# Slot tables of an expert router: the axis order of two matmul operands in SBUF

### What is the reference?

```python
probs = jax.nn.softmax(logits, axis=-1)
top_p, top_idx = jax.lax.top_k(probs, TOP_K)
...
h = jax.nn.gelu(jnp.einsum('end,edh->enh', xe, W1) + b1[:, None, :], approximate=False)
y = jnp.einsum('enh,ehd->end', h, W2) + b2[:, None, :]
y_tok = jnp.transpose(y, (1, 0, 2))
sel = jnp.take_along_axis(y_tok, top_idx[:, :, None], axis=1)
out = (weights[:, :, None] * sel).sum(axis=1)
```

### Which lines change?

Both operands are stored with the pick column as the outer axis, `[PC, P]` and `[PC, 2 * ST]`. TensorE then reads 128 and 210 neighbouring elements for each product. VectorE and ScalarE keep their order of work, through a rearranged view of the same buffers: the pick column is still innermost, so that neighbouring written elements now lie 128 elements apart in the places and 210 apart in the tokens. `pc_tile` and `pc_digits`, which are only read and written by VectorE and ScalarE, stay as they were. No instruction is added or taken away.

```diff
-        pc_at = [grid(BIG, 896 * (1 + s), P, PC, BF16) for s in range(2)]
+        pc_at = [grid(BIG, 896 * (1 + s), PC, P, BF16) for s in range(2)]
+        pc_at_by_place = [a.rearrange("p c n -> p n c") for a in pc_at]
         pc_tile = [grid(BIG, 2688 + 736 * s, ST, PC, BF16) for s in range(2)]
-        pc_tokens = [grid(W1A, R0 + 8 * NE + 1472 * s, 2 * ST, PC, BF16) for s in range(2)]
+        pc_tokens = [grid(W1A, R0 + 8 * NE + 1472 * s, PC, 2 * ST, BF16) for s in range(2)]
+        pc_by_slot = [a.rearrange("p c n -> p n c") for a in pc_tokens]
...
                 when(dve, tk_v, pc_used, g - 1)
-                tt(pc_at[s], pc_digits, cols(slot_at, P), ALU.is_equal)
+                tt(pc_at_by_place[s], pc_digits, cols(slot_at, P), ALU.is_equal)
                 tt(pc_tile[s], pc_digits[:, 0:ST, :], cols(slot_tile, ST), ALU.is_equal)
                 dve.drain()
                 dve.sem_inc(pc_ready, 1)
-                tt(pc_tokens[s][:, 0:ST, :], pc_tile[s], cols(pick_col, ST), ALU.mult)
+                tt(pc_by_slot[s][:, 0:ST, :], pc_tile[s], cols(pick_col, ST), ALU.mult)
...
-                cp(pc_tokens[g % 2][:, ST:2 * ST, :], pc_tile[g % 2], scale=row_1).then_inc(pc_rows, 1)
+                cp(pc_by_slot[g % 2][:, ST:2 * ST, :], pc_tile[g % 2], scale=row_1).then_inc(pc_rows, 1)
...
                 for c in range(PC):
-                    last = mm(B[5][:, 0:2 * ST], pc_at[g % 2][:, :, c], pc_tokens[g % 2][:, :, c], start=False, stop=False)
+                    last = mm(B[5][:, 0:2 * ST], pc_at[g % 2][:, c, :], pc_tokens[g % 2][:, c, :], start=False, stop=False)
```

### Where does the old version spend its time?

One profiled execution on the slowest core, in us unless ns is written; L12 is line 12 of the kernel. 1 busy time (PEld: TensorE's weight loads), 2 busy tenths in 40 slices (PEclk: granted clock), 3 DMA queues, 4 the chain that ended last, 5 costly groups with the idle time before them and its releaser, 6 DMA issues.

```text
span 2376.8 us, 50764 instructions
## 1 busy us (share of the span) xinstructions
PE 2121.1 (89%) x11974; PEld 1685.4 (71%) x11975; DVE 1228.3 (52%) x2165; ACT 1154.7 (49%) x2830; POOL 1366.4 (57%) x1380
## 2 busy tenths in 40 slices
PE   2999887889988888888989996689999999999997
PEld 1666555766666666666666674348999999999997
DVE  8998996555655655565655667442222222222221
ACT  3564335666666666666666665822322233222332
POOL 3424774777777777777777773014444544444443
PEclk9999888999999999999999999859999999999999
DMA  4000005333333333333333342647666666666663
GB/s 153 1 9 20 5 4 160 104 106 104 105 105 105 106 104 106 104 106 104 106 104 103 104 123 83 223 152 210 181 186 181 177 180 181 187 180 177 179 181 76
DMA packets 135355, 290.30 MB, mean 122 GB/s; under 512 B 28452, under 2 KB 76768, under 8 KB 135171
## 3 DMA queue, kind: packets, MB, share of 16 engines
q0 software_dynamic: 68736, 140.65, 23.6%
q1 hardware_dynamic: 66563, 149.00, 19.2%
HBM read 253.61 MB, written 34.37 MB: 121 GB/s over the span
## 4 chain that ended last, share of the span: by engine, by line
PE 54%; DVEq 12%; DVE 11%; issue 11%; POOL 9%; DMA 2%; ACT 0%; POOLq 0%; SPq 0%; ACTq 0%
PE B L1502 16%; PE B L1606 16%; PE B L1615 15%; POOL edge_rows L503 5%; DVE ACC L562 5%; POOL BIG L516 4%; DVEq L899 4%; DVEq L891 2%; DVEq L731 2%; PE B L1475 2%; PE B L1575 2%; DVE W2A L562 1%; DVE BIG L562 1%; DVEq L898 1%; PE B L1594 1%
## 5 line engine op out<-in xcount | busy, mean ns | idle before, releaser
L516 POOL DMA_INDIRECT BIG<-table,W2A x848 | 801.7, 945 | 279.1 <-issue 226.6
L562 DVE TENSOR_TENSOR ACC<-ACC,B 128x512 f32 x848 | 582.9, 687 | 397.2 <-PE B L1502 290.9
L1171 ACT ACTIVATE BIG<-B,SMALL 128x128 f32<-128x128 f32 (+1 forms) x889 | 250.4, 387 | 531.4 <-PE B L1606 531.4
L1502 PE MATMUL B<-BIG,W2A 128*128 128x256 f32 x1696 | 418.2, 390 | 74.9 <-DVE ACC L562 60.0
L1502 PE MATMUL B<-BIG 128*128 128x256 f32 x1696 | 415.7, 389 | 36.9 <-DVE ACC L562 19.2
L1502 PEld LDWEIGHTS B<-BIG,W2A 128*128 128x128 f32 x1696 | 290.6, 189 | 178.8 <-issue 153.1
L1502 PEld LDWEIGHTS B<-BIG 128*128 128x128 f32 x1696 | 298.6, 190 | 145.8 <-issue 105.1
L1606 PEld LDWEIGHTS B<-BIG,W1A 128*128 128x128 f32 x3360 | 393.4, 193 | 10.1 <-DVE BIG L565 2.6
L1606 PE MATMUL B<-BIG,W1A 128*128 128x128 f32 x3360 | 394.3, 276 | 3.8 <-DVE BIG L565 3.8
L1615 PE MATMUL B<-W2A,BIG 128*128 x1680 | 381.9, 381 | 1.8 <-issue 1.1
L536 POOL DMA_INDIRECT out_dram<-BIG,SMALL x105 | 170.5, 1623 | 342.4 <-DVE BIG L565 324.7
(11 more groups left out here) (250 smaller groups left out, 1949.5 us busy)
## 6 DMA issues: line engine op xcount, KB each, us to landing
W1A<-in_w SPq DMA_DIRECT2D x105, 1024.0 KB
BIG<-table,W2A POOLq DMA_INDIRECT x848
W2A<-in_w SPq DMA_DIRECT2D x1, 8192.0 KB, 27.7
token_x<-BIG SPq DMA_DIRECT2D x24, 256.0 KB, 2.1
out_dram<-ACC SPq DMA_DIRECT2D x1, 6144.0 KB
W2A<-in_x SPq DMA_DIRECT2D x1, 3584.0 KB, 13.4
table<-ACC SPq DMA_DIRECT2D x2, 1792.0 KB, 9.9
W2A<-in_x SPq DMA_DIRECT2D x1, 2560.0 KB
```

The lines of the kernel that those rows point to most:

```text
L516: pool.indirect_dma_start(G[h][:, u, :], None, table, bass.IndirectOffsetOnAxis(ap=dst_T[:, c:c + 1], axis=0)).then_inc(gath[h][u // 2], 16)
L562: return dve.tensor_tensor(o, a, b, op)
L1171: return nc.scalar.activation(o, i, fn, **kw)
L1502: last = mm(B[u][:, k * D:(k + 1) * D], OH[h % 2][:, u, k * P:(k + 1) * P], G[h][:, u, :], start=True, stop=True)
```

### How fast was the old version?

| | |
|---|---|
| time of the kernel, median of 3 runs (lowest, highest) | 2380.01 us (2377.7, 2381.26) |
| span of the profiled execution | 2376.8 us |
| time of the whole kernel in which TensorE is busy | 2121.1 us (89%) |
| VectorE, ScalarE, GpSimd busy | 1228.3, 1154.7, 1366.4 us |
| the 98 products of the slot tables, from first to last | 1548.39 to 1585.79 us |
| granted TensorE clock from 1534 to 1592 us | 0.50 |

### Faster or slower?

Slower: a run takes 3.1% more time than it did.

The kernel takes 2452.9 us after the change (2451.24 to 2455.42, four runs) against 2380.64 us before: the ratio is 1.0307, 95% interval 1.0293 to 1.0322. The change costs about 72 us.

What follows compares the result with a forecast made beforehand. VectorE was to bound the stage at 6.2 us a group: first group ready about 1551.0, six more 37.4 us, last products 2.9 us, end near 1591.3 instead of 1585.8, +5.5 us; set slightly higher, 2387 us, range 2371 to 2408.

Steps and rivals of the forecast that it cites:

- TensorE bounds the stage before the change, and all of it is on the path: Product stage: 98 matmuls at 382 ns, 37.4 us on the path; TensorE 5.3 us a group, VectorE about 3.1 us.
- Neighbouring reads speed up the products: TensorE's products: reading neighbouring elements was estimated at 0.21 us a product, 2.9 us for a group.
- VectorE becomes the bound, with a period that is the sum of its three operations and drains: VectorE's group: 2.8 + 0.9 + 2.3 + 0.2 = 6.2 us, above the 5.3 us of TensorE before.
- A strided element costs 1.5 ns, 2.0 ns at most for the range: Strided writes: 1.5 ns an element from scans, places 2.8 us, left tokens 2.3 us; 2.0 ns would give about +18 us.
- ScalarE stays behind VectorE: ScalarE's token write: 1.52 us a group, stays behind VectorE unless its strided write doubles.
- The rival, a strided store at one element in about 1.04 ns: VectorE's strided writes: about 1.04 ns an element and no more, group 4.6 us, time 2374 us; faster given 0.27.

### Why was the prediction wrong?

The main cause of the slowdown is the strided store of single 2-byte elements. It cost both writers 4.4 to 4.5 ns an element (128x1792 places 8.1 us instead of 1.1, 128x1470 tokens 6.5 us on VectorE instead of 0.9 and 6.6 us on ScalarE instead of 1.5). That made a group 15.56 us on VectorE, while TensorE had needed 5.3 us. A kernel with the same operand layout and the same quick products, but with contiguous stores, took 2381.74 us beside 2381.78 us for the kernel before: without the stride nothing of the 72 us that the change cost is left.

- **TensorE bounds the stage before the change, and all of it is on the path: right.** All 37.4 us of products were in the chain, and the 791 us after the stage didn't change.
- **Neighbouring reads speed up the products: right.** The prediction put a product at 0.21 us, from contiguous 128x49 products at 38 ns; measured were 18.3 / 98 = 0.187 us. Its working doesn't give the 0.21: scaled by the columns and the clock, 38 ns become 38 x 210 / 49 x 2 = 0.33 us, and 0.21 comes out only if part of the 38 ns doesn't grow with the columns, which it didn't say and no row showed. That the number was close is in part luck. It didn't decide the outcome, as VectorE bounds the stage with either. What it left open is which operand matters: with the weights alone contiguous 14 products took 5.43 us, with the moving operand alone 2.64 us. The Trainium skill ("SBUF — State Buffer", in the section on the DMA port swizzle) tells of 16-byte lines in which neighbours are read at the full rate. The moving operand agrees: steps of 28 bytes ran at 0.382 us a product, steps of 4 bytes and runs of 7 elements at 0.189 us. The weights don't show it: their steps of 28 bytes cost nothing in pace. For the 2-byte stores these lines are looked at below.
- **VectorE becomes the bound, with a period that is the sum of its three operations and drains: right.** With the measured durations the same sum gives 8.1 + 0.75 (what the tiles add after the places) + 6.5 + 0.2 = 15.55 us, and seven of them and 2.6 us for the last products 111.5 us; 111.67 us were measured.
- **A strided element costs 1.5 ns, 2.0 ns at most for the range: this step failed.** It came from scans of 49 float32 elements 32 bytes apart, on the ground that they were the only strided rows. They store whole 4-byte words; the change stores single 2-byte elements. The prediction allowed for a higher price because the steps are longer, 256 and 420 bytes; at steps of 14 bytes the price was still 4.0 ns, so long steps weren't the reason. Measured were 4.53 ns for the places and 4.40 ns for the tokens, three times the price, on two of VectorE's three operations in each group. At 6.2 us the predicted period lay just above the old bound, so the forecast was +5.5 us by its sum and +7 us as given; at 15.56 us the same sum is +70 us.
- **ScalarE stays behind VectorE: right as a statement about the path, though its store did far more than double, from 1.5 to 6.6 us.** The prediction had named a doubling as the exception. The store ran beside VectorE's third operation, of almost the same length, and ended only about 0.1 us later.
- **The rival, a strided store at one element in about 1.04 ns: refuted.** Losing the packed rate of contiguous bf16 is the small part. In the kernel with contiguous stores, one source was an element repeated along the innermost axis, and the places took 2.03 us, 1.13 ns an element against 0.6 ns before. The Trainium skill ("VectorE: DVE Perf Modes", "What auto-detection actually checks") gives the packed mode only when every tensor is 16-bit with steps of one; the 2.03 us for the places agree. If a stride in the output costs the packed rate in the same way, 3.4 ns an element remain that are something else.

What the something else is was narrowed by three runs. It isn't a long distance: neighbours 14 bytes apart instead of 420 cost 4.0 instead of 4.4 ns. It isn't the hop as such: with two picks side by side in a 4-byte word and then the same kind of hop, the places took 1.73 us instead of 8.1 and the tokens 1.57 and 1.70 us instead of 6.5 and 6.6. It isn't VectorE alone, since ScalarE shows nearly the same numbers, though only with VectorE writing beside it. What the slow stores have in common is that each 4-byte word was stored by halves, with a hop between them. That the half word is the reason is the simplest reading, but it isn't shown: no run stored single elements with hops shorter than 14 bytes, or pairs that lie across two words.

The small gain at 14 bytes points to a second condition. Of its steps one in eight stays within a block of 16 bytes, and all the steps of 256 and 420 bytes leave it. The left half became 6467 - 5869 = 598 ns shorter; over 1470 / 8 = 184 such steps this is 3.3 ns each, nearly the whole extra price of 4.40 - 1.13 = 3.3 ns, and ScalarE's 591 ns give 3.2 ns. This fits the 16-byte lines of the Trainium skill ("SBUF — State Buffer", in the section on the DMA port swizzle), by which an access that crosses to a new line pays. But a new line alone isn't dear here: each pair of picks went to a new line too, for 1.9 to 2.1 ns a pair on VectorE. So the price may be that of a single half word stored to a new line; one estimate from one layout doesn't show it. How the memory does this, whether it reads the word back first for example, no run shows. The Trainium skill ("Vector Engine (DVE) Microarchitecture Reference", "Measured stream behaviour on trn2") lists stores of 32-bit words that hop at every element at 1.71 to 2.51 ns each. The pairs of picks agree, with 1729 / 896 = 1.9 and 1568 / 735 = 2.1 ns a word; the price of single halves, 4.4 ns, lies well above its range.

### What carries over to other kernels?

When a transposed layout is made by the writer, price the store from a row with the same element size and the same step, not from a strided row of another type: here a single 2-byte element cost more than twice what an aligned pair in a 4-byte word did (4.4 ns against 1.9 to 2.1 ns on VectorE). Put two neighbours of the writer's innermost axis into one word: with the tokens in pairs of picks, TensorE read at a step of 4 bytes without loss, the writers lost little, and the kernel took 2367.87 us, against 2380.11 us for the kernel before. And only the moving operand's steps set the products' pace here, at the 1.2 GHz clock; storing the weights pick by pick as well bought nothing and cost VectorE 7 us a group.

### What did the runs show of the hardware that wasn't expected?

- A bf16 element stored away from its neighbour takes 4.0 (14 bytes on) to 4.5 ns (256 bytes on), on VectorE, and 4.1 (14 bytes on) to 4.5 ns (420 bytes on) on ScalarE while VectorE writes too; contiguous ones take 0.6 and 1.03 ns.
- A store of two bf16 neighbours in one aligned word with a hop after it takes 0.97 ns (places) and 1.07 ns (tokens) an element on VectorE and 1.16 ns on ScalarE.
- Weights of a 128x210 bf16 product may be read 28 bytes apart at no cost in pace (0.189 us), while the same step on the moving operand doubles the time (0.382 us); both at the 1.2 GHz clock.
